# Rows of one chunk in 64 made by TensorE with 0/1 matrices in a gather-based graph layer

## The diff under test

`x` is loaded into `z` before the loop. In one phase of four (from the fifth on, five times in all) the rows of the last chunk are made on the chip: `pick` is a 0/1 matrix for each of the 25 tiles of `x`, node number against source number, built by VectorE in four portions, one a phase; TensorE multiplies the 25 with the tiles of `z` and sums them in PSUM, spread between the chunks of four phases; ScalarE copies the result to `picked_rows`. The chunks that SyncE and ScalarE fetch row by row stay as they were. The source numbers come in by a further DMA, broadcast to all partitions, and ScalarE makes floats of them before the loop. Selects are built four chunks ahead, in eight slots.

```diff
--- before.py
+++ after.py
@@ -46,7 +46,13 @@
 LAST_AT = 10
 PERIOD = 2
 PERIODS = PHASES // PERIOD
-FIRST = PHASES - PERIODS * PERIOD
+PICK_PHASES = 4
+PICKS = (PHASES - 3) // PICK_PHASES
+FIRST = PHASES - PICKS * PICK_PHASES
+ROWS_FIRST = PHASES - PERIODS * PERIOD
+PICK_TILES = 7
+PICK_SKIP = PICK_PHASES * PICK_TILES - TILES
+PICK_START = 5
 SP_ROWS, ROW_LOAD = 80, 16
 ACT_ROWS, ACT_BLOCK = P - SP_ROWS, 8
 ROW_BYTES = 4 * DIM
@@ -62,8 +68,8 @@
 TABLE = BLOCKS * P
 FOLD_LAG = 2
 PAD_TILES = 2
-SEL_SLOTS, SUM_SLOTS = 4, 4
-LOOKAHEAD = 2
+SEL_SLOTS, SUM_SLOTS = 8, 4
+LOOKAHEAD = 4
 NODE_0 = PAD_TILES * P + SHIFT
 BN_STEPS = 4
 BN_PIECES = 2
@@ -108,6 +114,11 @@
         single_src = sb("single_src", [1, PERIODS, P], I32)
         single_at = sb("single_at", [1, PERIODS, P], I32)
         single_rows = sb("single_rows", [P, DIM])
+        pick_src = sb("pick_src", [P, PICKS + 1, P], I32)
+        pick_f = sb("pick_f", [P, PICKS + 2, P])
+        node_no = sb("node_no", [P, PICK_PHASES * PICK_TILES])
+        pick = sb("pick", [P, PICK_PHASES * PICK_TILES, P])
+        picked_rows = sb("picked_rows", [P, DIM])
         staged = sb("staged", [P, PARTS, PART], I32)
         rows = sb("rows", [P, PHASE, DIM])
         lattice = sb("lattice", [P, RELS, WINDOW])
@@ -164,6 +175,10 @@
         chunk_0_staged = sem("chunk_0_staged")
         first_staged = sem("first_staged")
         single_in, single_scaled = sem("single_in"), sem("single_scaled")
+        pick_in, pick_floats = sem("pick_in"), sem("pick_floats")
+        pick_built, pick_used = sem("pick_built"), sem("pick_used")
+        picked_copied = sem("picked_copied")
+        nodes_numbered = sem("nodes_numbered")
         sp_fetched, act_fetched = sem("sp_fetched"), sem("act_fetched")
         stage_loaded = [sem(f"stage_loaded{h}") for h in range(PARTS)]
         gathered = [sem(f"gathered{k}") for k in range(PHASE)]
@@ -280,8 +295,12 @@
                          dst[EDGES - (P - LAST_EDGES):EDGES].rearrange("(a b) -> a b", a=1)).then_inc(dst_in, 16)
             load_rest(sp, rel_rows, rel, rel_in)
             period = PERIOD * PHASE * P
-            sp.dma_start(single_src[:, :, :], src[FIRST * PHASE * P:PHASES * PHASE * P].rearrange(
+            sp.dma_start(single_src[:, :, :], src[ROWS_FIRST * PHASE * P:PHASES * PHASE * P].rearrange(
                 "(a j s) -> a j s", a=1, j=PERIODS)[:, :, period - P:period]).then_inc(single_in, 16)
+            apart = PICK_PHASES * PHASE * P
+            at = ((FIRST + 2) % PICK_PHASES * PHASE + PHASE - 1) * P
+            sp.dma_start(pick_src[:, :, :], src[0:(PICKS + 1) * apart].rearrange(
+                "(a n s) -> a n s", a=1, s=apart)[:, :, at:at + P].to_broadcast([P, PICKS + 1, P])).then_inc(pick_in, 16)
             sp.dma_start(w_sb[:, :, :, :], weight.rearrange("r (h p) o -> p r h o", p=P)).then_inc(weight_in, 16)
             with nc.allow_non_contiguous_dma(reason="256 values each"):
                 sp.dma_start(gamma_t[:, :], gamma.rearrange("(h p) -> p h", p=P)).then_inc(affine_in, 16)
@@ -301,11 +320,11 @@
                     for first in range(0, SP_ROWS, ROW_LOAD):
                         fetch_rows(sp, mybir.EngineType.SP, j, first, ROW_LOAD, sp_fetched)
 
+                load_x()
                 fetch_chunk(0)
-                load_x()
                 with sp.Fori(1, PERIODS) as j:
 
-                    sp.wait_ge(multiplied, (FIRST + j * PERIOD + 1) * PHASE)
+                    sp.wait_ge(multiplied, (ROWS_FIRST + j * PERIOD + 1) * PHASE)
                     fetch_chunk(j)
             with sp.Else():
                 load_x()
@@ -331,6 +350,9 @@
             pool.iota(lattice[:, :, :], pattern=[[REL_STRIDE, RELS], [1, WINDOW]], base=0, channel_multiplier=0,
                       allow_small_or_imprecise_dtypes=True).then_inc(consts, 1)
             pool.iota(chunk_no[:, 0, :], pattern=[[P, BLOCKS]], base=0, channel_multiplier=1).then_inc(consts, 1)
+
+            pool.iota(node_no[:, :], pattern=[[P, PICK_PHASES * PICK_TILES]], base=-PICK_SKIP * P, channel_multiplier=1,
+                      allow_small_or_imprecise_dtypes=True).then_inc(nodes_numbered, 1)
 
             def gather(slot, indices, done, edges=P):
                 pool.indirect_dma_start(
@@ -361,11 +383,12 @@
                         pool.sem_inc(part_started, 1)
                         gather_part(h, PART - (fetched and h == PARTS - 1))
 
-                for i in range(1, FIRST):
-                    gather_phase(i)
-                with pool.Fori(0, PERIODS) as j:
-                    for n in range(PERIOD):
-                        gather_phase(FIRST + j * PERIOD + n, fetched=(n == PERIOD - 1))
+                gather_phase(1)
+                gather_phase(2, fetched=True)
+                with pool.Fori(0, PICKS) as n:
+                    gather_phase(FIRST + n * PICK_PHASES)
+                    for a in range(1, PICK_PHASES):
+                        gather_phase(FIRST + n * PICK_PHASES + a, fetched=True)
                 for n in range(-(-REST // PART)):
                     pool.wait_ge(stage_loaded[n % PARTS], PHASES + 1 + n // PARTS)
                     left = REST - n * PART
@@ -428,6 +451,9 @@
                            ACT.Copy).then_inc(tile_cleared, 1)
             act.wait_ge(single_in, 16)
             act.activation(single_at[:, :, :], single_src[:, :, :], ACT.Copy, scale=float(ROW_BYTES)).then_inc(single_scaled, 1)
+            act.wait_ge(pick_in, 16)
+            act.activation(pick_f[:, 0:PICKS + 1, :], pick_src[:, :, :], ACT.Copy).then_inc(pick_floats, 1)
+            act.activation(pick_f[:, PICKS + 1, :], pick_src[:, PICKS, :], ACT.Copy).then_inc(pick_floats, 1)
 
             def affine(h, first, end):
 
@@ -451,7 +477,7 @@
                     act.wait_ge(multiplied, (i + 1) * PHASE + (h + 1) * PART)
                     stage(h, (i + 1) * PHASE + h * PART)
 
-                def run_phase(i, j=None, n=0):
+                def run_phase(i, j=None, n=0, picks=False):
                     for h in range(PARTS):
                         stage_next(i, h)
                         row = SP_ROWS + (n * PARTS + h) * ACT_BLOCK
@@ -461,6 +487,10 @@
                         if h == 1:
                             act.wait_ge(projected[0], i + 1)
                             copy_agg(0, (i - 1 + PAD_TILES) * P, P, agg_copied[0])
+                        if h == 2 and picks:
+
+                            act.wait_ge(pick_used, PICK_START + i - 1)
+                            act.activation(picked_rows[:, :], turned[:, 0, 0:DIM], ACT.Copy).then_inc(picked_copied, 1)
 
                     act.wait_ge(projected[1], i + 1)
                     copy_agg(1, (i - 1 + PAD_TILES) * P, P, agg_copied[1])
@@ -469,11 +499,15 @@
                                    ACT.Copy).then_inc(tile_cleared, 1)
 
                 act.wait_ge(single_scaled, 1)
-                for i in range(FIRST):
-                    run_phase(i)
-                with act.Fori(0, PERIODS) as j:
-                    for n in range(PERIOD):
-                        run_phase(FIRST + j * PERIOD + n, j, n)
+                run_phase(0)
+                for i in range(1, FIRST):
+                    run_phase(i, 0, i - 1)
+                with act.Fori(0, PICKS) as n:
+                    i = FIRST + n * PICK_PHASES
+                    run_phase(i, n * 2 + 1, 0)
+                    run_phase(i + 1, n * 2 + 1, 1)
+                    run_phase(i + 2, n * 2 + 2, 0, picks=True)
+                    run_phase(i + 3, n * 2 + 2, 1)
                 for n in range(PARTS, -(-REST // PART)):
                     stage_next(PHASES, n % PARTS)
                 for i in range(PHASES, TILES + 1):
@@ -604,6 +638,10 @@
             with dve.If(bad < 1):
                 dve.sem_inc(multiplied, PHASE)
                 dve.sem_inc(window_added, SUM_SLOTS)
+                dve.sem_inc(pick_used, PICK_START)
+                dve.sem_inc(picked_copied, 1)
+                dve.wait_ge(pick_floats, 2)
+                dve.wait_ge(nodes_numbered, 1)
                 for o in range(HALVES):
                     dve.sem_inc(agg_copied[o], 1)
 
@@ -631,6 +669,15 @@
                     dve.tensor_scalar(of, zeros[:, None, None, 0:WINDOW].to_broadcast([P, HALVES, RELS, WINDOW]),
                                       0.0, None, ALU.add).then_inc(margin_folded, 1)
                     dve.wait_ge(margin_folded, n + 1)
+
+                def build_pick(i):
+
+                    part = (i + PICK_PHASES - 1) & (PICK_PHASES - 1)
+                    n = (i + PICK_PHASES - 1) // PICK_PHASES
+                    tiles = bass.ds(part * PICK_TILES, PICK_TILES)
+                    dve.wait_ge(pick_used, i + 1)
+                    dve.tensor_tensor(pick[:, tiles, :], pick_f[:, bass.ds(n, 1), :].to_broadcast([P, PICK_TILES, P]),
+                                      node_no[:, tiles, None].to_broadcast([P, PICK_TILES, P]), ALU.is_equal).then_inc(pick_built, 1)
 
```

(57 more changed lines are left out.)

## The program it belongs to

```python
def _L0_gnn_ref(h, weight, gamma, beta, src, dst, rel):
    all_h = jnp.einsum('ni,rio->nro', h, weight)
    msg = all_h[src, rel]
    agg = jax.ops.segment_sum(msg, dst, num_segments=h.shape[0])
    mean = jnp.mean(agg, axis=0)
    var = jnp.mean(jnp.square(agg - mean), axis=0)
    return (agg - mean) * jax.lax.rsqrt(var + 1e-05) * gamma + beta

x = _layernorm(x + _L0_gnn_ref(x, weight, gamma, beta, src, dst, edge_type_8), axis=-1)
```

## The kernel as it stood

| | |
|---|---|
| median of 3 runs | 520.06 us (519.42 to 520.18) |
| the profiled execution | 519.85 us, its span 518.0 us |
| TensorE busy | 431.0 us (83%) |
| VectorE busy | 315.4 us (61%) |
| ScalarE busy | 99.6 us (19%) |
| GpSimd busy | 370.2 us (71%), 361.2 of it in 380 gathers |
| mean granted TensorE clock | 0.965 of full speed |
| moved by DMA | 60.54 MB, of it 49.78 MB by the queue of the gathers |

### Its profile

One profiled execution on the slowest core, in us unless ns is written; L12 is line 12 of the kernel. 1 busy time (PEld: TensorE's weight loads), 2 busy tenths in 40 slices (PEclk: granted clock), 3 DMA queues, 4 the chain that ended last, 5 costly groups with the idle time before them and its releaser, 6 DMA issues.

```text
span 518.0 us, 15120 instructions
## 1 busy us (share of the span) xinstructions
PE 431.0 (83%) x3338; PEld 404.2 (78%) x3338; DVE 315.4 (61%) x1015; ACT 99.6 (19%) x212; POOL 370.2 (71%) x399
## 2 busy tenths in 40 slices
PE   3789879878987988988887988988988988999873
PEld 1789869877877987877877878877978888889872
DVE  7466656765665555565665656565556656665486
ACT  6120220221121121121121111121111121120155
POOL 6777777777777777777777777777777777777212
PEclk9999999999999989999999989999889989999987
DMA  7534933333333333333333333333333333333006
GB/s 216 162 112 138 321 113 106 109 109 107 105 110 109 104 110 110 105 109 110 105 108 112 105 105 114 105 106 112 106 108 111 105 108 112 105 109 107 19 26 223
DMA packets 31875, 60.54 MB, mean 117 GB/s; under 512 B 8811, under 2 KB 19714, under 8 KB 31858
## 3 DMA queue, kind: packets, MB, share of 16 engines
q0 software_dynamic: 18240, 49.78, 33.2%
q1 hardware_dynamic: 12148, 9.81, 6.2%
q10 hardware_dynamic: 1470, 0.74, 0.5%
HBM read 57.11 MB, written 3.20 MB: 116 GB/s over the span
## 4 chain that ended last, share of the span: by engine, by line
PE 61%; DVE 10%; issue 9%; DVEq 8%; POOL 5%; DMA 2%; ACTq 2%; ACT 1%; SPq 0%; POOLq 0%
PE sums L843 33%; PE proj L807 27%; POOL rows L336 5%; DVEq L640 4%; DVE select L612 3%; DVE ring L618 2%; DVE ring L629 2%; ACTq L230 1%; DVE ring L631 1%; DVEq L629 1%; DMA single_rows<-in_x 1%; ACT z L518 1%; DMA rows<-in_x,staged 1%; DVE ln_stats L741 1%; DVEq L639 1%
## 5 line engine op out<-in xcount | busy, mean ns | idle before, releaser
L336 POOL DMA_INDIRECT rows<-in_x,staged x380 | 361.2, 950 | 117.2 <-issue 107.7
L843 PE MATMUL sums<-select,rows 128*128 128x128 f32 x1520 | 252.0, 292 | 65.2 <-DVE select L612 45.0
L843 PEld LDWEIGHTS sums<-select,rows 128*128 128x128 f32 x1520 | 208.0, 199 | 88.1 <-DVE select L612 45.8
L807 PE MATMUL proj<-ring,w_sb 128*128 (+1 forms) x1664 | 250.1, 281 | 0.0
L618 DVE TENSOR_TENSOR ring<-ring,sums 128x256 f32 x391 | 164.9, 422 | 135.6 <-PE sums L843 131.1
L807 PEld LDWEIGHTS proj<-ring,w_sb 128*128 128x128 f32 x1664 | 221.8, 198 | 0.1
L612 DVE TENSOR_SCALAR select<-lattice,key 128x128 f32<-128x128 f32 x391 | 125.2, 320 | 12.1 <-DVE ring L631 7.7
L412 ACT ACTIVATE staged<-source 128x4 int32 (+1 forms) x97 | 19.6, 203 | 251.5 <-PE sums L843 247.5
L467 ACT ACTIVATE ring<-zeros 128x2048 f32 (+1 forms) x23 | 43.9, 1910 | 0.0
L415 ACT ACTIVATE agg_t<-proj 128x128 f32 (+1 forms) x52 | 14.4, 277 | 148.0 <-issue 118.9
L629 DVE TENSOR_TENSOR ring<-ring (+1 forms) x24 | 10.2, 426 | 39.4 <-issue 39.4
(11 more groups left out here) (87 smaller groups left out, 75.1 us busy)
## 6 DMA issues: line engine op xcount, KB each, us to landing
single_rows<-in_x SPq DMA_DIRECT2D x880, 1.0 KB
single_rows<-in_x ACTq DMA_DIRECT2D x528, 1.0 KB
rows<-in_x,staged POOLq DMA_INDIRECT x380
z<-in_x SPq DMA_DIRECT2D x1, 3072.0 KB
w_sb<-in_L_gnn_weight SPq DMA_DIRECT2D x1, 2048.0 KB, 10.1
out<-z SPq DMA_DIRECT2D x3, 640.0 KB
out<-z SPq DMA_DIRECT2D x1, 512.0 KB
out<-z SPq DMA_DIRECT2D x1, 384.0 KB
```

Of the source, the lines that this page charges most:

```text
L336: pool.indirect_dma_start(out=rows[0:edges, slot, :], out_offset=None, in_=x[:, :], in_offset=bass.IndirectOffsetOnAxis(ap=indices, axis=0 ...
L807: last = pe.matmul(proj[:, o, 0:P], w_sb[:, r, h, o * P:(o + 1) * P], ring[:, h, r, bass.ds(at, P)], start=(m == 0), stop=(m == STEPS // 2 ...
L843: last = pe.matmul(sums[:, k % SUM_SLOTS, half], rows[:, k, half] if period is None else single_rows[:, half], select[:, k % SEL_SLOTS, :, ...
```

## Expected

The prediction took GpSimd's gather issue to bound the steady part, with TensorE following. From 520.1 us it took off 6.3 for five gathers and added 1.0 at the start: 514.8 us, between 512.3 and 521.

## On the chip

The kernel now needs 3.3% more time.

The changed kernel takes 537.12 us (median of 4 runs, 534.11 to 538.99) against 519.85 us of the kernel before on the same chip: a ratio of 1.0333, 95% interval 1.0304 to 1.0363. The forecast was 514.8 us. The profiled span went from 518.0 to 534.4 us.

A forecast was written before the change was run, and what follows sets the result against it.

The forecast's parts named there:

- What bounds the kernel: Steady part: GpSimd's gather issue sets the time, successive gathers starting 1.25 us apart; TensorE only follows.
- What is saved: Gathers on GpSimd: 375 left of 380, so 5 x 1.25 = 6.3 us off the path that sets the end.
- The further matmuls off the path, given the longer look-ahead: TensorE: 25 matmuls over four phases add 2.8 us a phase, making 17 us against 19.1 us of gathers.
- its stops at the hand-over: Between phases: selects four ahead leave about 1.2 us of VectorE's 1.71 us before the fold; TensorE reaches 18.2 us.
- The strongest way to a slower time that was named: If stops between chunks stay, TensorE passes the gathers' 19.1 us, costing up to 50 us over 20 phases; slower 0.14.
- the 19.0 us a phase that it started from: TensorE's pace if the stops between chunks stay, about 19.0 us a phase, to which 2.8 us would be added.
- VectorE's compare inside its idle time: VectorE: a compare of 896 elements a phase, about 1 us, fits inside its idle time.
- The load and conversion at the start as 1 us: At the start, the extra load and conversion hold back the first selects and weights, estimated at 1 us.
- The range: Whole kernel: 514.8 us, between 512.3 and 521; faster 0.79, same 0.07, slower 0.14.

## Review

### Why the prediction was wrong

The changed kernel took 537.12 us where 519.85 were measured before. The main cause is that two pieces of preparation stop GpSimd, whose gathers are issued one after the other from start to end and set the time: GpSimd's idle gap of 11.2 us near the start, from the broadcast load, and 10.0 us by which VectorE's compare stretches gathers. The forecast gave the first 1 us and the second nothing. With the compare in a one-input form and the load from separate addresses (which leaves the pick matrices zero) the kernel took 515.25 us, 21.9 us less.

1. **What bounds the kernel: right.** The forecast had the issue of gathers every 1.25 us as the limit, and TensorE as the follower. In the 515.25 us kernel no gather waits over 0.3 us for its indices from 150 to 400 us, so it held with the further matmuls too.

2. **What is saved: right.** 380 gathers became 375, 5 x 1.25 = 6.25 us. Without the two costs the time was 515.25 us; the forecast was 514.8. That they agree to 0.5 us is in part luck: the forecast holds 1 us for the start, which that kernel didn't lose there, while its gathers beside a compare took 0.7 us more and its end, after the start of the last gather, 0.9 us more (39.6 against 38.75 us).

3. **The further matmuls off the path, given the longer look-ahead: right.** Two records of a 256-column matmul take 0.44 us back to back (one group starts at 200.00 and the next group at 200.44 us in the changed kernel), as worked out, and none has idle time before it. The forecast had TensorE at 17 us of work a phase of 19.1 us, and at 18.2 with its stops at the hand-over; in the 515.25 us kernel it was busy 231.5 of 250 us, which is 17.7 of 19.1. The forecast made this hang on the look-ahead, and rightly: with selects built two chunks ahead, and all else as in the 515.25 us kernel, it took 532.30 us. TensorE's 2 us stop per phase for a select made it fall behind, and so did the clock, which fell to 1.2 GHz four times after such a stop (6.8 us of TensorE's time). The strongest way to a slower time that was named, TensorE passing the gathers, is real but isn't what happened; the 19.0 us a phase that it started from stands in no row of the forecast.

4. **VectorE's compare inside its idle time: wrong, +10 us.** Its length was right (1.09 us measured, about 1 forecast), its price wasn't. It was reckoned against VectorE's idle time only, and the price fell on GpSimd. A gather that starts while the compare runs ends 0.81 to 0.83 us after the compare ends, so the 40 gathers that touch a compare mean 1.202 us in place of 0.952. The compare reads two tensors from SBUF. Made by seven tensor_scalar instructions with one tensor and a scalar per partition, the matrices took VectorE more time (35.5 against 25.2 us) and the kernel less: 525.99 us. The compare alone put into the kernel before cost 6.1 us. The length of the instruction isn't it: in the kernel before, the 0.43 us fold (once a phase VectorE adds one part of `ring` to another, both in SBUF) stretched gathers to 1.00 to 1.13 us, and the 0.42 us addition to the window, with one of its inputs in PSUM, left them at 0.94 to 0.95 us.
```profile
204.60 0.43 DVE L629 TENSOR_TENSOR ring<-ring  x1 [1.71 <-issue]
...
204.76 1.09 POOL L336 DMA_INDIRECT rows<-in_x,staged  x1 [0.31 <-issue]
```

   The fold's addition ran from 204.60 to 205.03 us, and the gather that started at 204.76 took 1.09 us in place of 0.95. The forecast read the first of these lines for VectorE's idle time, and made no use of the second.

5. **The load and conversion at the start as 1 us: wrong, 10.9 us.** The forecast took this 1 us as an estimate, with no row behind it. The load of 384 KB took 14.1 us to land, all DMA moved 31 to 81 GB/s in the meantime, and the 2 MB of weights behind it in the same queue landed 25.8 us after issue, where they had taken 10.1. Two waits followed each other: VectorE for the floats until 20.8 us, TensorE for the weights until 31.8 us; the first of GpSimd's slots could be refilled at 35.0 us. The wait for the weights ended last and set this; what the one for the floats would cost alone, no run shows. The 128 partitions read the same six pieces of 512 bytes. With 768 separate pieces, the same bytes in the same place of the queue, the load landed in 4.0 us, the weights in 11.8, the gap was gone, and the kernel took 525.01 us. So the cause is the load in its broadcast form, 128 partitions reading the same pieces, and not the bytes, the packets or the earlier load of `x`. Why that form is slow stays open: the pieces also came from another tensor and lay otherwise, and no run separates this.

6. **The range.** Its upper end, 521 us, left 6.2 us of room, less than either of the two misses. The forecast asked of TensorE's further work whether it would hold up the gathers, but priced the compare by the engine that carries it out alone.

### What to carry to other kernels

Where one engine issues without a pause, ask of each instruction added anywhere what it does to that engine: with gathers issued by GpSimd, each VectorE compare of 1.09 us with two tensors from SBUF held one gather back by up to 0.85 us, so use a form with one tensor and a scalar per partition, even if it takes VectorE longer. A broadcast from HBM to all partitions is to be priced by its own landing time (14.1 us here), not by that of a load of as many bytes (4.0 us). Keeping a load that is wanted late behind one that is wanted early, and its wait out of the way of the loop, would be the other remedy; no run here tried it. Free time that a follower needs to catch up is to be summed stop by stop: here two more selects ahead were worth 17 us once TensorE had the further matmuls.

### What the runs showed of the hardware

- A gather of 128 rows (950 ns on GpSimd) that starts at least 0.1 us after a VectorE compare with two SBUF inputs has started, and over 0.1 us before its end, is held until the compare ends, and needs 0.81 to 0.83 us more from there. One that started with the compare (within 0.02 us), before it, or in its last 0.1 us took 0.94 to 0.95 us, and the compare took 1.09 to 1.13 us beside it. The cost of one compare of 1.09 us was 0 to 0.85 us, by where it fell; 0.43 us on average in the changed kernel and 0.26 us in the kernel before with the compare added.
- 768 pieces of 512 bytes took 14.1 us from issue to landing when all partitions read the same six pieces, and 4.0 us when each piece had an address of its own (in another tensor). During the slow load the other transfers slowed too: 31 to 38 GB/s of all DMA from 9 to 15 us, where 331 to 363 GB/s were moved otherwise.
- The granted TensorE clock, a mean of 0.965 in the kernel before, was 0.993 in the changed kernel, at 2.4 GHz all through the steady part (1.00 in the stretches from 80 to 460 us). TensorE was busy there 232.1 of 250 us against 215.0 before. The higher clock took nothing from the time, as TensorE didn't set it. With selects two chunks ahead and all else as in the 515.25 us kernel, TensorE stopped about 2 us once a phase, and four of these stops were followed by a stretch at 1.2 GHz that cost it 1.7 us each. The kernel before had such stops too (2.1 to 2.4 us) and such stretches. With four ahead its longest stop from 40 to 460 us was 1.27 us, and the clock stayed at 2.4 GHz there.
